# Stacks of the first two images in three row pieces, image statistics inside the first convolutions, 20 warm-up products

## The edit

The stacks of images 0 and 1 are copied in three pieces, chunks 0 and 1, chunk 2, chunks 3 and 4, where there were two (0 to 2, 3 and 4). Their copies are issued ahead of the loads of image 3 and of a part of image 2. Means of image 1 move from ahead of the convolutions into convolution 0, its variances into convolution 1; means and variances of image 2 move from convolutions 1 and 2 to 3 and 4. The warm-up products are 20 in one row, where they were 24, 3 and 4 with the statistics of image 1 between them. ScalarE's and VectorE's early work is put in another order, and three entries of the table of normalisations per step differ.

```diff
--- before.py
+++ after.py
@@ -76,7 +76,7 @@
 MIX_LAG, STORE_LAG = 3, 5
 
 
-NORMALISED = [10, 10, 10, 12, 13, 15, 15, 17, 19, 20, 20, 22, 23, 24]
+NORMALISED = [10, 10, 10, 10, 12, 13, 15, 16, 18, 19, 20, 22, 23, 24]
 NORM_AHEAD = 11
 MEASURED = [15, 16, 17, 19, 20, 21, 22, 24, 25, 27, 28, 29]
 STATS_AHEAD = 18
@@ -92,13 +92,13 @@
 VECTOR_LOW = (0, 1)
 POOL_XN = (2, 5, 6, 10, 11)
 SCALAR_XN = (3, 4, 7, 8, 9)
-EARLY_Y = 2
+EARLY_Y = 3
 TAPS_AFTER = 1
 SLIPPED = (3,)
-WARM_UP = (24, 3, 4)
+WARM_UP = 20
 PIECES = [(0, 0), (1, 1), (2, 2), (3, 4)]
 QUARTERS = [(0, 0), (1, 1), (2, 2), (3, NCH - 1)]
-HALVES = [(0, 2), (3, NCH - 1)]
+FIRST_PIECES = [[(0, 1), (2, 2), (3, NCH - 1)], [(0, 1), (2, 2), (3, NCH - 1)], [(0, 2), (3, NCH - 1)]]
 
 
 T_TAPS = 0
@@ -190,7 +190,7 @@
         lo_made = sem("lo_made")
         first_lo_made = sem("first_lo_made")
         stack_loaded = [sem(f"stack_loaded{s}") for s in range(ER)]
-        first_stacked = [[sem(f"first_stacked{m}_{h}") for h in range(2)] for m in range(HALVED)]
+        first_stacked = [[sem(f"first_stacked{m}_{h}") for h in range(len(FIRST_PIECES[m]))] for m in range(HALVED)]
         rest_loaded = [sem(f"rest_loaded{s}") for s in range(ER)]
         y_made = sem("y_made")
         y_hi_made = sem("y_hi_made")
@@ -227,7 +227,7 @@
         def wait_stacked(eng, m):
 
             if m < HALVED:
-                for h in range(2):
+                for h in range(len(FIRST_PIECES[m])):
                     eng.wait_ge(first_stacked[m][h], 16 * COPIES)
             else:
                 n = m // ER
@@ -297,7 +297,7 @@
 
             def stack_first(m, copy, h):
 
-                first, last = HALVES[h]
+                first, last = FIRST_PIECES[m][h]
                 sp.wait_ge(stack_zeroed[m], ZEROED[m])
                 if copy < 2:
                     sp.wait_ge(hi_made, NCH * m + last + 1)
@@ -312,33 +312,40 @@
             for k, (first, last) in enumerate(PIECES):
                 a, b = ROW0[first] * HW, (ROW0[last] + ROWS[last]) * HW
                 sp.dma_start(images[:, 0, a:b], x_d[0, :, a:b]).then_inc(first_loaded[k], 16)
-            for m in (1, 2):
-                for q in range(len(QUARTERS)):
-                    load(m, q)
-            for q in (0, 1):
-                load(3, q)
-            for copy in range(COPIES):
+            for q in range(len(QUARTERS)):
+                load(1, q)
+            for q in (0, 1, 2):
+                load(2, q)
+            for copy in (0, 1):
                 stack_first(0, copy, 0)
-            load(3, 2)
+            load(2, 3)
+            stack_first(0, 2, 0)
             for copy in range(COPIES):
                 stack_first(0, copy, 1)
-            load(3, 3)
-            for q in (0, 1):
-                load(4, q)
+            load(3, 0)
             for copy in range(COPIES):
+                stack_first(0, copy, 2)
+            for q in (1, 2, 3):
+                load(3, q)
+            load(4, 0)
+            for copy in (0, 1):
                 stack_first(1, copy, 0)
-            for q in (2, 3):
-                load(4, q)
+            load(4, 1)
+            stack_first(1, 2, 0)
             for copy in range(COPIES):
                 stack_first(1, copy, 1)
-            for q in (0, 1):
-                load(5, q)
+            load(4, 2)
+            for copy in range(COPIES):
+                stack_first(1, copy, 2)
+            load(4, 3)
+            load(5, 0)
             for copy in range(COPIES):
                 stack_first(2, copy, 0)
-            for q in (2, 3):
+            for q in (1, 2):
                 load(5, q)
             for copy in range(COPIES):
                 stack_first(2, copy, 1)
+            load(5, 3)
             for t in range(T + STORE_LAG):
                 for m in range(HALVED, B):
                     if t == normalised_step(m) + 1:
@@ -492,18 +499,19 @@
             nc.scalar.activation(mix_rows, mix_rows, ACT.Identity, scale=mix_inv[:, 0:1]).then_inc(mix_scaled, 1)
             act.wait_ge(mix_scaled, 1)
             nc.scalar.activation(mix_w16[:, 0, :], mix_rows, ACT.Identity).then_inc(mix_scaled, 1)
+            y_hi(0)
             deviation(1)
             place_free(1)
-            for t in range(NCH, NCH + 3):
+            for t in (NCH, NCH + 1):
                 high_part(t)
+            y_hi(1)
+            high_part(NCH + 2)
             normalised_chunk(7).then_inc(second_xn_made, 1)
-            y_hi(0)
+            y_hi(2)
             for t in range(NCH + 3, 2 * NCH):
                 high_part(t)
-            y_hi(1)
+                normalised_chunk(t).then_inc(second_xn_made, 1)
             deviation(2)
-            for t in (8, 9):
-                normalised_chunk(t).then_inc(second_xn_made, 1)
             for t in range(EARLY_Y, T):
                 for m in range(FIRST, B):
                     if m not in SLIPPED and t == CHAIN_STEP[m] + 2:
@@ -693,6 +701,7 @@
             dve.wait_ge(norm_ready, 1)
             for t in range(2):
                 first_normalise(t)
+            for t in range(2):
                 first_low_part(t)
             for c in range(NCH):
                 stats_piece(1, c)
@@ -704,9 +713,9 @@
             for c in range(1, NCH):
                 stats_piece(2, c)
             channel_stats(2)
+            y_lo(0)
             channel_gap(2)
             channel_spread(2)
-            y_lo(0)
 
             for t in range(T):
                 chain(t, 0)
@@ -714,11 +723,12 @@
                     add_residual(i)
                 chain(t, 1)
                 if t == 1:
+                    y_lo(1)
                     scale_and_bias(2)
                 for i in range(measured(t), measured(t + 1)):
                     stats_piece(i // NCH, i % NCH)
                 chain(t, 2)
-                if t > 0:
+                if t > 1:
                     y_lo(t)
                 chain(t, 3)
             for t in range(mixed_by(T - 2), T):
@@ -730,12 +740,14 @@
 
                 m, c = divmod(t, NCH)
                 if m < HALVED:
-                    if c in (0, 2):
-                        pe.wait_ge(first_stacked[m][c // 2], 16 * COPIES)
+                    for h, (first, last) in enumerate(FIRST_PIECES[m]):
+                        if (c == 0 and first <= 1) or (c > 0 and first == c + 1):
+                            pe.wait_ge(first_stacked[m][h], 16 * COPIES)
                 elif c == 0:
                     wait_stacked(pe, m)
                 wait(pe, y_lo_made, t + 1 - YR)
                 for k in range(PASSES):
+                    first_statistics(t, k)
                     if k == PASSES // 2:
                         middle_statistics(t)
                     for j in range(TILES):
@@ -788,11 +800,17 @@
                     nc.tensor.matmul(out_ps[0:96, 0, 0:TILES * 120], stacked[:, ER - 1, 0, 0:96],
                                      stacked[:, ER - 1, :, 0:120], start=True, stop=True)
 
+            def first_statistics(t, k):
+                if (t, k) == (0, 6):
+                    means(1)
+                if (t, k) == (1, 1):
+                    variances(1)
+                if (t, k) == (3, 4):
+                    means(2)
+                if (t, k) == (4, 1):
+                    variances(2)
+
             def middle_statistics(t):
-                if t == 1:
-                    means(2)
-                if t == 2:
-                    variances(2)
                 for m in range(FIRST, B):
                     if m in SLIPPED and t == CHAIN_STEP[m] + 2:
                         means(m)
@@ -807,11 +825,7 @@
             pe.wait_ge(tables_loaded, 16)
             means(0)
             variances(0)
-            warm_up(WARM_UP[0])
-            means(1)
-            warm_up(WARM_UP[1])
-            variances(1)
-            warm_up(WARM_UP[2])
+            warm_up(WARM_UP)
             pe.wait_ge(weights_made, TILES)
             for t in range(T):
                 conv(t)
```

## The computation

```python
def _gn(v, G=32, eps=1e-5):
    B_, C_, H_, W_ = v.shape
    g = v.reshape(B_, G, C_ // G, H_, W_)
    m = jnp.mean(g, axis=(2, 3, 4), keepdims=True)
    s = jnp.var(g, axis=(2, 3, 4), keepdims=True)
    return ((g - m) / jnp.sqrt(s + eps)).reshape(v.shape)

yc = _dwconv(xc, cen_tensor)
yh = _dwconv(xh, dir_tensor[:, None, :])
yv = _dwconv(xv, dir_tensor[:, :, None])
yd1 = _dwconv(xd1, dir_tensor[:, :, None] * eye)
yd2 = _dwconv(xd2, dir_tensor[:, :, None] * eye[:, ::-1])
mix = lambda Wm, t: jnp.einsum('oc,bchw->bohw', Wm, t)
out_cen = mix(cen2cen, yc) + mix(par2cen, yh + yv) + mix(dia2cen, yd1 + yd2)
od_cen = mix(cen2dir, yc)
out_dirs = [od_cen + mix(dir2dir, t) for t in (yh, yv, yd1, yd2)]
...
x = x + _L0_conv_ref(_gn(x), ...)     # x: (128, 128, 48, 48) float32
```

## Where the time went without the edit

| | before |
|---|---|
| median time of 3 runs | 226.07 us (226.01 to 229.07) |
| profiled execution: its time | 226.12 us |
| its span on the slowest core (all cores) | 224.3 us (222.8 to 224.3) |
| granted TensorE clock, by core | 0.994 to 1.000 |
| TensorE busy | 203.2 us (91%) |
| VectorE, ScalarE, GpSimd busy | 173.8, 161.0, 136.6 us |
| TensorE idle ahead of its 2880 convolution products | 2.8 us |
| TensorE idle ahead of the means' products | 13.2 us, 11.1 of it once at the start |
| DMA share of 16 engines, 0 to 22 us, 22 to 33 us, 33 to 45 us | 0.89, 0.97, 1.01 |

### Its profile

The page is one execution under the profiler, slowest core; times in us unless marked ns, Lnnn a source line. Parts: engine busy times, 40 slices in busy tenths (PEclk is TensorE's granted clock), DMA queues, the critical chain, the costliest instruction groups (busy, mean ns, idle before and its releaser), DMA issues.

```text
span 224.3 us, 9687 instructions; the slowest of 8 cores (222.8 to 224.3 us)
## 1 busy us (share of the span) xinstructions
PE 203.2 (91%) x4127; PEld 169.9 (76%) x4127; DVE 173.8 (77%) x406; ACT 161.0 (72%) x254; POOL 136.6 (61%) x172
## 2 busy tenths in 40 slices
PE   0088999899996999999999999999999999999992
PEld 0044599679994799977899867959999879997670
DVE  3778898999989488798796979888978865546453
ACT  7255998979887587887796978878788888532230
POOL 9925886686867539585767757594857576620000
PEclk9999999999999999999999999999999999999999
DMA  7899999999999997999999999999999939495225
GB/s 172 235 313 319 314 317 352 362 334 313 323 390 341 334 313 272 308 332 368 328 375 278 410 313 403 327 368 305 350 354 332 369 142 355 151 347 225 96 117 172
DMA packets 30714, 68.02 MB, mean 303 GB/s; under 512 B 6736, under 2 KB 20560, under 8 KB 30672
## 3 DMA queue, kind: packets, MB, share of 16 engines
q1 hardware_dynamic: 24288, 55.26, 72.7%
q0 software_dynamic: 6240, 11.99, 15.4%
q10 hardware_dynamic: 144, 0.17, 0.3%
HBM read 19.05 MB, written 18.87 MB: 169 GB/s over the span
## 4 chain that ended last, share of the span: by engine, by line
PE 77%; DVE 8%; ACT 7%; DMA 3%; issue 2%; SPq 1%; DVEq 0%; ACTq 0%
PE y_ps L748 56%; PE out_ps L761 19%; ACT split L450 3%; DMA images<-x 3%; DVE piece_stats L539 3%; ACT xn_piece L444 2%; ACT y_sb L466 2%; DVE images L637 1%; DVE y_sb L630 1%; PE stat_ps L780 1%; PE stat_ps L772 1%; DVE split L622 1%; SPq L314 1%; DVE chan_stats L543 0%; DVE newton L571 0%
## 5 line engine op out<-in xcount | busy, mean ns | idle before, releaser
L748 PE MATMUL y_ps<-stacked,conv_w 128*32 128x480 f16 (+1 forms) x2880 | 179.7, 361 | 2.8 <-issue 2.8
L748 PEld LDWEIGHTS y_ps<-stacked,conv_w 128*32 128x32 f16 x2880 | 132.4, 96 | 22.4 <-issue 4.5
L392 POOL TENSOR_TENSOR split<-xn_piece,split 128x480 f16<-128x480 f32 (+1 forms) x75 | 76.8, 1035 | 50.6 <-ACT split L450 48.8
L761 PE MATMUL out_ps<-y_sb,mix_w 128*32 128x480 f16 (+1 forms) x960 | 86.0, 358 | 0.1
L466 ACT ACTIVATE y_sb<-y_ps,y_scale 128x480 f16<-128x480 f32 (+1 forms) x80 | 51.4, 642 | 42.1 <-PE y_ps L748 41.9
L630 DVE SCALAR_TENSOR_TENSOR y_sb<-y_ps,y_scale,y_sb 128x480 f16<-128x480 f32 (+1 forms) x80 | 54.8, 686 | 25.0 <-ACT y_sb L466 24.5
L450 ACT ACTIVATE split<-images,norm_bias,norm_scale 128x480 f16<-128x480 f32 (+1 forms) x80 | 60.2, 761 | 2.8 <-DVE norm_bias L581 2.8
L539 DVE BATCH_NORM_STATS2 piece_stats<-images 128x6 f32<-128x480 f32 (+1 forms) x80 | 49.6, 631 | 10.3 <-DMA images<-x 10.3
L444 ACT ACTIVATE xn_piece<-images,norm_bias,norm_scale 128x480 f32<-128x480 f32 (+1 forms) x71 | 54.0, 761 | 3.7 <-DVE norm_bias L581 3.6
L761 PEld LDWEIGHTS out_ps<-y_sb,mix_w 128*32 128x32 f16 x960 | 50.4, 96 | 6.5 <-DVE images L637 0.6
L637 DVE SCALAR_TENSOR_TENSOR images<-out_ps,images 128x480 f32<-128x480 f32 (+1 forms) x80 | 50.0, 628 | 0.0
(11 more groups left out here) (40 smaller groups left out, 49.9 us busy)
## 6 DMA issues: line engine op xcount, KB each, us to landing
out<-images SPq DMA_DIRECT2D x49, 240.0 KB, 6.2
stacked<-split SPq DMA_DIRECT2D x39, 299.8 KB, 4.5
stacked<-split POOLq DMA_DIRECT2D x78, 149.9 KB, 5.3
images<-x SPq DMA_DIRECT2D x48, 240.0 KB, 6.7
images<-x SPq DMA_DIRECT2D x16, 432.0 KB, 6.4
out<-images SPq DMA_DIRECT2D x15, 432.0 KB, 7.1
stacked<-split SPq DMA_DIRECT2D x9, 375.0 KB, 4.5
stacked<-split SPq DMA_DIRECT2D x9, 224.5 KB, 4.4
```

The source lines that it names most:

```text
L392: nc.gpsimd.tensor_tensor(rows(split[:, m % NR, 1, :], at, ROWS[c]), xn(t).rearrange("p (r w) -> p r w", w=HW), rows(split[:, m % NR, 0, : ...
L748: mm = nc.tensor.matmul(y_ps[WIDE * j:WIDE * (j + 1), t % YR, 0:ROWS[c] * HW], conv_w16[:, j, k, :], rows(stacked[:, m % ER, j, :], BASE + ...
L761: mm = nc.tensor.matmul(out_ps[own, t % OR, 0:n], mix_w16[:, w, own], y_sb[:, t % YS, y, 0:n], start=(k == 0), stop=(k == 2))
```

## Timing with the edit

The edit cost 3.9% of the run time.

The changed kernel took 234.76 us (median of 4 runs, 233.3 to 235.7) against 226.04 us before: a ratio of 1.039, 95% interval 1.033 to 1.045. It is slower by 8.7 us, and the forecast was 225.7 us. The profiled execution spans 233.1 us on its slowest core (core 5) and 228.2 to 233.1 us over the cores.

A forecast was written before the change was run, and what follows sets the result against it. TensorE, busy for 203.2 of 224.3 us, was taken to set the time. Of 1.3 us gained at the start most is given back at image 1, leaving 0.35 us: 225.7 us, between 224.4 and 226.9 us with 8 chances in 10.

The forecast's parts named there:

- a first convolution earlier by x gives x: Whole kernel: TensorE sets the time, so an earlier first convolution shortens it by as much, if no later stack is late.
- The idle time of 2.8 us ahead of all its convolutions: TensorE before the change: its convolutions wait 2.8 us in all, given with its 203.2 busy of 224.3 us.
- the last copy of the first piece would land at 20.7 us: Start: last copy issued at about 17.2 us lands at 20.7 us, not 21.4 us; 1.3 us gained at the start.
- the bias of image 1 would end at 25.1 us: Image 1: statistics wait for convolutions 0 and 1, so its bias ends at about 25.1 us, against 22.9 us before.
- convolution 5 would start at about 32.6 us: Image 1's stack: convolution 5 could start at 31.6 us but waits until about 32.6 us; before, it began at 32.95 us.
- Later pieces have some microseconds of slack, so 0.35 us is left: After image 1: later pieces have slack of some microseconds, so a net gain of 0.35 us remains, giving 225.7 us.
- the strongest way to a slower time: Early convolutions: about two idle microseconds may drop the clock, slowing convolutions 0 and 1: about 227.3 us; no separate chance given.

## Review

### Why the prediction was wrong

The change cost 8.7 us (ratio 1.039). The largest cause that the runs show, good for about half of it, is that the statistics of images 1 and 2 were put inside the first convolutions, or later inside them. VectorE works in order, so it stood still for these small products and the square roots behind them (8.2 to 11.5 us between 16 and 48 us, 1.9 to 2.0 us before), and all that it had to do for image 3 came later: image 3's bias ended at 45.6 us instead of 38.7 us (medians of the cores), and the copies of its stack started at 56.6 us instead of 47.5 us, 9.1 us later. Convolution 15, the first of image 3, needs that stack, and on half of the cores it had no slack before; after the change it started 0.1 us behind the stack's last landing on all 8. Moving image 2's statistics alone into convolutions 3 and 4 of the old kernel made it slower by a factor of 1.021 (1.016 to 1.026), with start, warm-up and loads untouched. Those statistics took along the order of a few steps of ScalarE and VectorE, which no run parted from them. Putting both images' statistics back into the changed kernel took the ratio from 1.039 to 1.022. The parts act on one chain and don't add up: issuing one 432 KB load behind a stack copy and not ahead of it, alone, took the ratio to 1.025, so that late copy is a cause of nearly the same size in the changed kernel.

Point by point:

- That TensorE sets the time and that a first convolution earlier by x gives x, provided that no later stack is late: the condition was taken as met, and it was not. The idle time of 2.8 us ahead of all its convolutions was read as a proof of slack elsewhere. It showed the opposite of slack in one place: 2.15 us of it stood at 72.70 us, ahead of the first convolution of image 4, and on other cores up to 1.1 us stood ahead of that of image 3. The stacks of later images were already just in time. With convolution 0 at 20.9 us, 1.4 us sooner than before the change (the last copy of the first piece issued ahead of the load), the kernel still took 232.35 us, a ratio of 1.025.
- That the last copy of the first piece would land at 20.7 us, 3.5 us after its issue: wrong. It was issued at 17.9 us behind a 432 KB load and took 5.2 us; convolution 0 started at 23.2 us in the median, 0.9 us later than before. The 3.5 us was the median of the three copies before; the last of them had taken 3.7 to 4.2 us. Issued ahead of that load, it took 3.4 to 3.5 us and let convolution 0 start at 20.9 us. The Trainium skill, "DMA: Bandwidth & Descriptors", section "Queues, rings and completion order", says that the DMAs of one issuing engine share its ring on each DMA engine and that descriptors are taken in the order of the ring. The times of this third copy, 4.7 to 5.5 us behind the load and 3.4 to 3.5 us ahead of it over the cores, agree with it.
- That the bias of image 1 would end at 25.1 us, as its means and variances follow the convolutions: the mechanism was right, the size was off. It ended at 29.1 us in the median, 6.0 us after the 23.1 us of before, since the convolutions started late and ran at half clock. With 42 warm-up products, the clock full but the start as late, it ended at 27.5 us.
- That convolution 5 would start at about 32.6 us after a short wait: it waited 0.5 to 2.0 us, as forecast in kind, but started at 37.4 us in the median. Of these 4.8 us the late bias of image 1 makes 4.0; the landing of the last copy (3.9 to 5.4 us) was about what was reckoned (3.5 to 4.5 us).
- "Later pieces have some microseconds of slack, so 0.35 us is left": this is the step that failed most. No row stood behind this slack, and it left out image 3. The move of image 2's statistics from convolutions 1 and 2 to 3 and 4 got no term at all, although VectorE's square-root steps for image 2 stand ahead of its measurements of image 3. With image 1's statistics put back in the changed kernel, VectorE still idled 4.3 us for the means of image 2, and image 3's channel statistics were complete 5.6 us late on the core looked at, 4.6 us in the median.
- The clock: named as the strongest way to a slower time, with two idle microseconds and 227.3 us. The idle stretch was 3.1 to 5.2 us, and 7 of 8 cores fell to 1.2 GHz for some 3 to 7 us. In the old kernel with a short warm-up it fell as well, on 6 of 8 cores, and the time grew by 0.4% only. Keeping the clock full through convolutions 0 to 4 of the changed kernel with 42 warm-up products gave 239.3 us (ratio 1.057): TensorE came earlier to the stack of image 3, which was no earlier, waited 1.9 to 4.2 us on 7 of 8 cores, and on 4 of them lost the clock there. So the first fall of the clock is real, and not what set the end. The second one, at convolution 5, came behind a late stack on 5 of 8 cores; no run took it away alone. The old kernel with image 2's statistics late had neither fall on 6 of 8 cores and lost 2.1%. The Trainium skill, "TensorE: Matmul & The Clock Gate", section "Part 1: The HAM clock gate", says that the clock has two levels, is lowered after idleness, and is watched in windows that do not start with the kernel. The trace agrees in the levels, as the granted clock has only the values 1.00 and 0.50, and in the idleness ahead of this fall, 3.1 to 5.2 us; cores with like pauses differed, which fits the windows.
- The table of normalisations was not looked at in the forecast. Its three entries for image 3 alone cost 0.4% (1.000 to 1.008), and taking them out of the change gained nothing (1.043). Three further entries, for image 2, differ too and were in no run by themselves.

What stays open: why the kernel with 42 warm-up products is slower than the change itself (1.057 against 1.039). In the profiled executions the slowest core takes 14.7 us from convolution 15 to convolution 20, against 11.9 us in the change: the half clock behind the longer wait, 1.7 us on convolution 15 and about 1 us on the next ones. That covers the 2.9 us between these two executions, but no run parted it from the rest. Nor was a full split of the 8.7 us made: the three pieces, the rest of the new order of loads, and the new order of ScalarE's and VectorE's early work were in no run by themselves.

### What to carry to other kernels

A small product that other engines wait for belongs where its input is ready, or somewhat ahead of a stretch that has its own inputs. Inside a long stretch it ties every engine behind it to the start of that stretch, and an engine that works in order passes the wait on to work that has nothing to do with it. Follow such a move down each in-order engine to the next image, not only to the image that it concerns.

Before counting a gain at the start, find the first later buffer that arrives just in time, on every core and not on the slowest alone. Here a few tenths of a microsecond of idle time ahead of image 3 and image 4, on some cores, marked the two stacks that set the pace.

A copy that ends a wait should be issued ahead of large loads of the same queue, even if its input is ready a little later than the queue is free. Here that order alone was worth 1.4% of the time.

### What the runs showed of the hardware

- The granted clock did not fall after a fixed pause. In the changed kernel core 1 lost it with a wait of 3.06 us ahead of convolution 0, while core 3 kept it through 3.66 us; core 6 waited 4.12 us, ran its first 24 products in 1.53 us, and fell at 24.8 us with TensorE at work again. The second fall came beside waits of 1.2 to 2.0 us ahead of convolution 5 on cores 0, 2, 3, 4 and 5, and not on cores 1 and 7 with 1.29 and 1.77 us.
- The first warm-up products, from 12.44 us on, started 0.40 us apart, and those from 15.3 us on 0.20 us apart (core 5), though the profile gives 1.00 as the granted clock for the whole stretch. At such a start the spacing is the surer sign of the level.
- The third copy of the first piece took 4.7 to 5.5 us to land behind a 432 KB load, and 3.4 to 3.5 us where all three copies stood ahead of that load.
- The last of the six copies of image 3's stack on GpSimd's queue took 8.7 us to land on the slowest core (61.74 to 70.4 us), and the five ahead of it 6 to 7 us each.
